# One product and one copy for the fired counts of both neuron layers, a last group finished by VectorE in halves, and new orders of work

**Trace summary.** How to read it: one execution, slowest core, us unless ns; L and a number is a source line. 1 busy time by engine, 2 the same in 40 slices (tenths; PEclk the granted TensorE clock), 3 DMA queues, 4 the chain that set the end, 5 groups by cost and what they waited for, 6 DMA issues and landing times. The chain is left out here.

```text
span 666.3 us, 9752 instructions
## 1 busy us (share of the span) xinstructions
PE 588.5 (88%) x2241; PEld 364.2 (55%) x2241; DVE 565.4 (85%) x1532; ACT 535.1 (80%) x849; POOL 412.5 (62%) x576
## 2 busy tenths in 40 slices
PE   1366699999999999999999999999999999999982
PEld 0122256575655656565656656565756565656661
DVE  2968888999999999999999999989899889875532
ACT  5666788979797988979797988979797988957662
POOL 3453446577767677677667677776837663464453
PEclk9759799999999999999999999999999999999997
DMA  8010000000010101010010101010000101000001
GB/s 287 1 32 16 18 17 16 17 27 7 17 33 17 32 17 32 17 33 0 17 33 17 31 18 31 17 32 17 24 10 0 33 1 32 1 16 2 16 1 31
DMA packets 26558, 17.02 MB, mean 26 GB/s; under 512 B 1152, under 2 KB 25728, under 8 KB 26240
## 3 DMA queue, kind: packets, MB, share of 16 engines
q1 hardware_dynamic: 26496, 16.34, 8.0%
HBM read 12.14 MB, written 4.19 MB: 25 GB/s over the span
## 5 line engine op out<-in xcount | busy, mean ns | idle before, releaser
L2231 PE MATMUL p_f<-a_lo,w_hi 128*128 128x512 f32 x320 | 135.0, 422 | 7.9 <-DVE a_lo L287 6.9
L902 ACT ACTIVATE hid<-p_f,scale 128x512 f32<-128x512 f32 x128 | 87.9, 687 | 61.0 <-PE p_f L2231 60.4
L2231 PE MATMUL p_f<-a_hi,w_hi 128*128 128x512 f32 x320 | 125.8, 393 | 0.0
L2231 PE MATMUL p_f<-b_lo,w_hi 128*128 128x512 f32 x256 | 111.6, 436 | 2.8 <-DVE b_lo L287 1.3
L2231 PE MATMUL p_f<-b_hi,w_hi 128*128 128x512 f32 x256 | 100.6, 393 | 0.0
L896 ACT ACTIVATE a_hi<-hid 128x512 fp32r<-128x512 f32 x128 | 78.7, 630 | 10.6 <-DVE hid L1636 9.1
L426 POOL TENSOR_TENSOR nd<-factors,pq 128x512 f32<-128x512 f32 x32 | 38.3, 1196 | 71.3 <-DVE pq L1503 71.3
L287 DVE TENSOR_TENSOR a_lo<-hid,a_hi 128x512 fp32r<-128x512 f32 x96 | 74.9, 798 | 7.4 <-ACT a_hi L896 6.5
L2231 PEld LDWEIGHTS p_f<-a_lo,w_hi 128*128 128x128 f32 x320 | 60.3, 188 | 31.7 <-ACT a_hi L896 12.7
L410 POOL TENSOR_TENSOR rstd<-var,minus_half 128x4 f32<-128x4 f32 x64 | 69.6, 1092 | 1.6
L287 POOL TENSOR_TENSOR a_lo<-hid,a_hi 128x512 fp32r<-128x512 f32 x32 | 48.0, 1499 | 30.2 <-ACT a_hi L896 30.0
(11 more groups left out here) (141 smaller groups left out, 1448.7 us busy)
## 6 DMA issues: line engine op xcount, KB each, us to landing
xa<-in_x SPq DMA_DIRECT2D x16, 256.0 KB, 2.8
xb<-in_x SPq DMA_DIRECT2D x16, 256.0 KB, 3.0
out<-y_out SPq DMA_DIRECT2D x16, 256.0 KB, 3.3
kk<-in_ffn SPq DMA_DIRECT2D x1, 1024.0 KB, 7.2
hid<-in_ffn SPq DMA_DIRECT2D x1, 1024.0 KB, 9.8
mix<-in_mix SPq DMA_DIRECT2D x1, 512.0 KB, 6.4
gate<-in_ffn SPq DMA_DIRECT2D x1, 512.0 KB, 5.8
mix<-in_mix SPq DMA_DIRECT2D x1, 320.0 KB, 3.8
```

Of the source, the lines that this page charges most:

```text
L902: act.activation(hid[:, m], p_f[m % 2][:, :], ACT.Gelu, scale=scale[:, 1 + layer, m:m + 1]).then_inc(s_gelu[layer], 1)
L2231: last = pe.matmul(out_, w[:, b], x[:, k], start=(k == 0 and t == 0), stop=(k == n - 1 and t == len(terms) - 1))
```

**Starting point.**

- median of three runs: 667.36 us (666.34 to 667.45)
- the profiled execution: its time, its span: 668.46 us, 666.3 us
- mean granted clock of TensorE: 0.966
- TensorE matmuls busy: 588.5 us (88%), 2241 matmuls
- VectorE busy: 565.4 us (85%)
- ScalarE busy: 535.1 us (80%)
- GpSimd busy: 412.5 us (62%)

**Task.**

```python
def _L0_attn_ref(x, ...):
    x = x + lif(time_mix(layer_norm(x, ln1_s, ln1_b), tmk, tmv, tmr, w_decay, u_first, Wk, Wv, Wr, Wo))
    x = x + lif(channel_mix(layer_norm(x, ln2_s, ln2_b), f_tmk, f_tmr, fWk, fWr, fWv))
    return x

def lif(x):                      # over time; s is 1 where the neuron fires, else 0
    def step(v, xt):
        v = v + (xt - v) / TAU
        s = spike(v - VTH)
        return (v * (1.0 - s), s)
...
def _L0_ffn_ref(x, w1_w, w1_s, w2_w, w2_s, h1_w, h1_s, h2_w, h2_s, w3_w, w3_s):
    h = jax.nn.silu(_tlin(x, w1_w, w1_s)) * _tlin(x, w2_w, w2_s)
    h = jax.nn.gelu(_tlin(h, h1_w, h1_s), approximate=False)
    h = jax.nn.gelu(_tlin(h, h2_w, h2_s), approximate=False)
    return _tlin(h, w3_w, w3_s)
x = L0_attn_x
x = x + _layernorm(_L0_attn_ref(_layernorm(x, axis=-1), ...), axis=-1)
x = x + _layernorm(_L0_ffn_ref(_layernorm(x, axis=-1), ...), axis=-1)
```

**Modification.** The fired counts of both layers share one tile of two columns. Once per turn one product sums both columns (layer 1's count of group g - 1 and layer 0's of group g), and one copy takes both out of PSUM. There are 17 such pairs instead of 32. For the last group GpSimd no longer does `norm_5` and `residual_5`; VectorE normalises and adds it in two halves, and each half has a store of its own. The lists of all four compute engines are in a new order, in the opening, in the turns and in the ending; the lists of the turns of VectorE, GpSimd and ScalarE also begin at another point of the cycle.

```diff
-        fired = [sb(f"fired{k}", [P, 1], BF16) for k in range(2)]
-        fired_all = [sb(f"fired_all{k}", [P, 1]) for k in range(2)]
+        fired = sb("fired", [P, 2], BF16)
+        fired_all = sb("fired_all", [P, 2])
...
-                if i >= 4:
+                if 4 <= i < GROUPS + 3:
                     store(G[i - 4])
-            sp.wait_ge(s_stored, 16 * GROUPS)
+            for h in range(2):
+                sp.wait_ge(s_last_out, h + 1)
+                sp.dma_start(out_tiles[GROUPS - 1][:, 2 * h:2 * h + 2],
+                             y_out[:, 2 * h:2 * h + 2]).then_inc(s_stored, 16)
+            sp.wait_ge(s_stored, 16 * (GROUPS + 1))
...
             def neurons(k, g):
-                pool.wait_ge(s_fired_all[k], g.n + 1)
+                pool.wait_ge(s_fired_all, g.n + 1 + k)
...
-            def fired_flag(k, g):
-
-                dve.wait_ge(s_fired_sum[k], g.n + 1)
-                wait(dve, s_spikes[k], g.n)
-                dve.tensor_copy(fired_all[k][0:1, :], p_m[0][0:1, 2 * k:2 * k + 1]).then_inc(s_fired_all[k], 1)
+            def fired_flags(g):
+
+                dve.wait_ge(s_fired_sum, g.n + 1)
+                wait(dve, s_spikes[0], g.n)
+                wait(dve, s_spikes[1], g.n - 1)
+                dve.tensor_copy(fired_all[0:1, :], p_m[0][0:1, 0:2]).then_inc(s_fired_all, 1)
...
+            def last_norm(g, h):
+
+                dve.wait_ge(s_shift5, g.n + 1)
+                dve.wait_ge(s_rstd[5], g.n + 1)
+                for j in (2 * h, 2 * h + 1):
+                    last = dve.tensor_scalar(f_out[:, j], f_out[:, j], rstd5[:, j:j + 1], shift5[:, j:j + 1], ALU.mult,
+                                             ALU.add)
+                last.then_inc(s_last_n, 1)
+
+            def last_sum(g, h):
+
+                dve.wait_ge(s_last_n, h + 1)
+                wait(dve, s_stored, 16 * g.n)
+                dve.tensor_tensor(y_out[:, 2 * h:2 * h + 2], f_out[:, 2 * h:2 * h + 2],
+                                  xres[:, g.par, 2 * h:2 * h + 2], ALU.add).then_inc(s_last_out, 1)
...
-                def fired_sum(k, g):
-
-                    pe.wait_ge(s_fired[k], g.n + 1)
-                    pe.matmul(p_m[0][:, 2 * k:2 * k + 1], ones16[:, :], fired[k][:, :], start=True,
-                              stop=True).then_inc(s_fired_sum[k], 1)
+                def fired_sum(g):
+
+                    if g.n < GROUPS:
+                        pe.wait_ge(s_fired[0], g.n + 1)
+                    wait(pe, s_fired[1], g.n)
+                    pe.matmul(p_m[0][:, 0:2], ones16[:, :], fired[:, :], start=True, stop=True).then_inc(s_fired_sum, 1)
```

TensorE's list of a turn, where the two products become one:

```diff
                     after(pe, s_h_in[1], g[2].n)
-                    fired_sum(1, g[2])
+                    fired_sum(g[1])
                     after(pe, s_gelu[1], g[3].n, HB, 1)
                     hidden(1, g[3], 2)
                     after(pe, s_x2, g[2].n)
                     spikes_turned(1, g[2])
-                    after(pe, s_fired_all[1], g[2].n)
-                    fired_sum(0, g[1])
                     after(pe, s_gelu[1], g[3].n, HB, 2)
                     hidden(1, g[3], 3)
```

The end of VectorE's list and of GpSimd's:

```diff
                 stats_5(G[15])
                 moments_5(G[15])
+                last_norm(G[15], 0)
+                last_norm(G[15], 1)
+                last_sum(G[15], 0)
+                last_sum(G[15], 1)
...
                 offset_5(G[15])
-                norm_5(G[15])
-                residual_5(G[15])
```

More of the change, by code:

```diff
@@ L307, in build @@
         FIRST, LAST = 5, 12
-        G = [Group(n) for n in range(GROUPS)]
+        G = [Group(n) for n in range(GROUPS + 1)]
         def groups(i):
@@ new lines, in opening @@
+                weighted_sum(G[3], 0)
+                variance(5, G[0])
+                offset_3(G[1])
+                rstd(5, G[0])
+                low(1, G[1], 1)
+                offset_5(G[0])
+                shift_1(G[4])
+                norm_5(G[0])
+                neurons(1, G[2])
+                neurons(0, G[3])
+                low(2, G[1], 0)
+                low(2, G[1], 2)
+                residual_5(G[0])
+                variance(3, G[2])
+                variance(2, G[3])
@@ new lines, in opening @@
+                rstd(2, G[3])
+                rstd(3, G[2])
+                variance(1, G[5])
+                shift_2(G[3])
+                variance(4, G[2])
+                rstd(4, G[2])
+                low(3, G[1], 0)
+                rstd(1, G[5])
+                weighted_sum(G[4], 1)
+                offset_3(G[2])
+                offset_1(G[5])
+                norm_0(G[5])
+                weighted_sum(G[4], 0)
+                variance(5, G[1])
+            def turn(g):
+                rstd(5, g[4])
+                offset_5(g[4])
+                low(1, g[3], 1)
+                norm_5(g[4])
+                shift_1(g[0])
+                neurons(1, g[2])
+                low(2, g[3], 0)
+                neurons(0, g[1])
+                residual_5(g[4])
+                low(2, g[3], 2)
+                variance(2, g[1])
+                rstd(2, g[1])
+                variance(3, g[2])
+                rstd(3, g[2])
+                variance(1, g[-1])
+                shift_2(g[1])
+                variance(4, g[2])
+                rstd(4, g[2])
+                rstd(1, g[-1])
+                low(3, g[3], 0)
+                weighted_sum(g[0], 1)
+                offset_1(g[-1])
+                offset_3(g[2])
+                norm_0(g[-1])
+                weighted_sum(g[0], 0)
+                variance(5, g[3])
@@ L966, in opening @@
                 z_2(G[1])
+                bounds(G[2])
+                tanh_1(G[2])
                 under(G[2], 0)
-                tanh_1(G[2])
-                bounds(G[2])
                 under(G[2], 1)
@@ L1064, in turn @@
                 tanh_1(g[1])
-                high(3, g[4], 1)
+                bounds(g[1])
                 high(3, g[4], 2)
@@ L1719, in opening @@
                 maximum(G[2])
+                rest_max()
                 norm_2(G[1])
@@ new lines, in opening @@
+                low(3, G[0], 3)
+                f0(G[1])
+                sum_over_time(G[3], 1)
+                relu(G[2], 2)
+                terms(G[3], 1)
+                moments_1(G[5])
+                denominator(G[3])
+                terms(G[3], 0)
+                sum_over_time(G[3], 0)
+                stats_5(G[0])
+                moments_5(G[0])
+                swiglu(G[1], 0)
+                numerator(G[3])
+                swiglu(G[1], 1)
+                ratio(G[3])
+                ratio_end(G[3])
@@ new lines, in opening @@
+                swiglu(G[1], 2)
+                swiglu(G[1], 3)
+                low(1, G[1], 0)
+                low(1, G[1], 2)
+                low(1, G[1], 3)
+                fire(0, G[3])
+                neuron_input_2(G[2])
+                fire(1, G[2])
+                stats_1(G[6])
+                mix_1(G[4], 0)
+                fired_flags(G[3])
+                mix_1(G[4], 1)
+                mix_1(G[4], 2)
+                add_2(G[2])
+                stats_3(G[2])
+                low(2, G[1], 1)
@@ new lines, in opening @@
+                add_1(G[3])
+                moments_3(G[2])
+                low(2, G[1], 3)
+                stats_2(G[3])
+                moments_2(G[3])
+                maximum(G[4])
+                excess(G[4])
+                norm_2(G[3])
+                residual_3(G[2])
+                bounds(G[4])
+                stats_4(G[2])
+                moments_4(G[2])
+                mix_2(G[3], 0)
+                mix_2(G[3], 1)
+                low(3, G[1], 2)
+                low(3, G[1], 1)
@@ new lines, in opening @@
+                relu(G[3], 0)
+                norm_4(G[2])
+                low(3, G[1], 3)
+                sum_over_time(G[4], 1)
+                relu(G[3], 2)
+                f0(G[2])
+                denominator(G[4])
+                terms(G[4], 1)
+                terms(G[4], 0)
+                sum_over_time(G[4], 0)
+                stats_5(G[1])
+                moments_5(G[1])
+                swiglu(G[2], 0)
+                numerator(G[4])
+                swiglu(G[2], 1)
+                ratio(G[4])
@@ new lines, in opening @@
+                ratio_end(G[4])
+                swiglu(G[2], 2)
+                swiglu(G[2], 3)
+                low(1, G[2], 0)
+                low(1, G[2], 2)
+                low(1, G[2], 3)
+                neuron_input_2(G[3])
+                fire(1, G[3])
+                fire(0, G[4])
+                moments_1(G[6])
+                mix_1(G[5], 0)
+                fired_flags(G[4])
+                mix_1(G[5], 1)
+                mix_1(G[5], 2)
+            def turn(g):
+                add_2(g[2])
+                low(2, g[3], 1)
+                stats_3(g[2])
+                add_1(g[1])
+                stats_2(g[1])
+                low(2, g[3], 3)
+                moments_2(g[1])
+                maximum(g[0])
```

(148 more changed lines are left out.)

1081 lines of the change are left out of this document (389 added, 692 removed).

**Outcome.** Change in run time: -0.32%.

The changed kernel took 665.52 us (median of 20 runs, 663.13 to 667.16) beside 667.48 us (665.84 to 669.23, 20 runs) for the kernel before: ratio 0.9968, 95% interval 0.9959 to 0.9977. That is 2.0 us less, where 4.1 us less were forecast, and it lies in the range given (657.5 to 667.8 us). The profiled run took 664.78 us, with a span of 662.8 us.

What follows compares the result with a forecast made beforehand. The prediction took TensorE to bound the turns (busy 58.14 of 60 us) and a serial chain of waits the end. Its terms gave 667.36 - 1.6 - 1.7 - 0.8 = 663.3 us, range 657.5 to 667.8 us.

Steps and rivals of the forecast that it cites:

- The end: Last group: VectorE normalises, adds and stores in halves in about 1.7 us in place of GpSimd's 3.2; 1.6 us less.
- The counts: Mostly in the turns: 15 products of 0.167 us fall away from TensorE, with 15 VectorE copies; 1.7 us less.
- The new orders: Turns and opening: reordered lists only win back TensorE's idle time and the less filled opening; 0.8 us less, wide error.
- The way that was named for a slower end: Joint count's product waits for both counts: 0.5 us in each of 16 groups, about 672 us; slower given 0.14.

**Why the prediction was right in its direction and its range, and half wrong in its size.**

The main cause of the measured 2.0 us is the end. With VectorE's finish of the last group alone, the kernel before took 665.15 us beside 667.17 us, as much less as the whole change brings. Everything else cancels out: in the turns and the draining 4.2 us were won, and TensorE's branch, moved to a place where nothing else kept TensorE waiting, lost 4.3 us. With only the branch put back, the changed kernel took 661.21 us. Each of these two is larger than the whole result and neither was foreseen; that they cancel, and leave a total inside the range, is luck.

- The end was forecast at 1.6 us: GpSimd's 1.74 and 1.26 us replaced by VectorE's pieces, estimated from its statistics and a subtraction. It measured 1.7 us between the traces and 2.0 us (0.9969 of the time, 0.9958 to 0.9980) by itself. VectorE took 1.11 and 0.75 us, a little more than the 0.88 us (four statistics) and 0.69 us (a subtraction) that the estimate went by, and the first store was issued while the second half was added. This step held.
- The counts were forecast at 1.7 us, as 15 products of 0.167 us that lie mostly on TensorE's path. This term was too large. A product's duration is not what it holds TensorE for: the removed one stood beside bf16 transposes, where it moved its successors by 0.06 us (0.58 against 0.52 us in the two traces). With the counts joined alone, seven turns took 260.24 us in place of 260.46, and the whole kernel 672.78 us, 5.6 us more than before (3.9 of the 4.2 us between the two traces lie in the draining, where that edit had to move other steps too). With the counts parted again in the changed kernel, it took 666.19 us beside 665.52, which the intervals don't separate. By stage the joint count even cost 3.2 us in the turns (258.47 us against 255.27 with parted counts) and won 2.8 in the draining. In the turns it lets GpSimd's addition of y_out start early: with parted counts GpSimd waited 6.2 us for the second copy ahead of that addition, and with the joint one it meets VectorE's subtraction (below). The forecast counted what a product takes from TensorE and left out what its copy sets free on GpSimd.
- The new orders were forecast at 0.8 us, with the reasoning that they could only win back idle time and that TensorE's list of a turn stays nearly the same. Both halves of that failed, as they won more than that in one place and lost as much in another. (TensorE's list of a turn, too, begins at another point of the cycle, and the product of v stands elsewhere in it.) In the turns and the draining they won 4.2 us (498.21 to 494.02 us from group 1's last step to group 15's; with the counts parted 493.59, so it is not the counts' doing). Which of the reordered steps won it was not tried; in the turns TensorE's waits for VectorE's a_lo, 4.7 us before, are gone. In the opening they lost, through something that no list of busy times shows: TensorE's branch. In the kernel before, its gap ran beside a wait of 3.18 us for a normalised tile; in the changed kernel TensorE stood still for 4.91 us with no releaser in the trace, and its granted clock fell from 1.00 to 0.50, so that the first MLP products took 0.63 in place of 0.39 us. With the branch put back early the changed kernel took 4.3 us less; with the branch put late the kernel before took 671.93 us, 4.8 us more, with a gap of 4.70 us; and with the flag written 15 us ahead of the late branch the gap was still 4.78 us.
- What the gap consists of is not fully shown. In it 16 KB were moved twice by DMA with no transfer issued, in a queue that the profile calls "instruction", and the three kernels with a late branch all have two such packets in the gap. The Trainium skill, page "Runtime: NRT & Kernel Launch", section "Instruction fetch mechanics", says that instructions come in blocks of 16 KiB, in sequence, and that a taken branch to a block outside the window makes the engine wait for a DMA. The two transfers agree with that in size and in when they begin, but the second was over 2.7 us before TensorE went on, and what fills that time stays open. A compare-and-branch is given at about 108 ns in the Trainium skill, page "Advanced Engine Details and Errata", section "Control Flow Timing"; the gap here is some 45 times that, so that figure cannot stand for a far one.
- The way that was named for a slower end, a wait of 0.5 us for the joint count in each group, did not come about: VectorE's waits for the count's product fell from 6.2 to 3.0 us, and TensorE's waits for the marks ahead of a count were 2.2 us in the whole kernel, in two places, beside 1.5 us in three before.
- The turns could have brought more. In seven of nine meetings GpSimd's addition of y_out began ahead of VectorE's subtraction b_lo, which then took up to 1.74 us in place of 0.68, and TensorE waited 0.94 to 1.02 us; in the other two it didn't wait. Of the seven turns from group 1's last step to group 8's, the one in which VectorE came first took 36.10 us, the others 36.98 to 37.15; the other turn in which it came first, just before these, took 37.18. With parted counts, where the two steps no longer meet in these turns, six of the seven took 36.39 to 36.51 us and one 36.68. That the order of the two steps sets this was read from the traces and not tried by itself.

**What to carry to other kernels.**

When lists are reordered, look where each engine's branches lie: the jump over a long list left TensorE idle for nearly 5 us with nothing to wait for that the trace shows, so it belongs where the engine must wait anyway; making its flag earlier changed nothing. Price a removed matmul by how much earlier its successors start in the trace, not by its duration, and ask which step of another engine its result sets free and what that step will collide with. And what lies behind the last product of the last group is serial: moving it to the faster engine brought all that its rows promised.

**What the runs showed of the hardware.**

- TensorE's gap at the branch was 4.70, 4.78 and 4.91 us in three kernels, with no releaser in the trace and, in one of them, the flag written 15 us earlier. Each gap has two packets of 16 KB in a DMA queue of the kind "instruction".
- A 128x2 bf16 product among fp32r products held the stream for 0.14 us, where its row says 0.18; a 128x1 one beside bf16 transposes held it for 0.06 us, where its row says 0.17.
- Which of VectorE and GpSimd came first, mostly by 0.13 us or less, decided which one was held up, and with it whether TensorE then waited about 1 us (seven meetings) or not (two): a 128x512 subtraction of VectorE went from 0.68 to 1.72 us, a 128x512 addition of GpSimd from 1.30 to 1.83.
